# First cross-attention batch's keys, scores and exponentials issued in the self-attention block; context transposed on the host; index weights computed in the value-gate products

## The diff under test

- The index weights are put beside the value gate's (`NVG = 256 + 4` columns): stage `a_vg` makes one 260-column product per 128 tokens, early in the batch, in place of `b_vg` and of the 4-column products in `a_ik`. The weight chunks are reordered to match, the second one being these 520 columns.
- The host hands over the context transposed; the PE transposes of `x_ct` and `c_ct` go, and the context's low half is made on POOL instead of DVE.
- The self block's list gets batch 0's mask term (`x_ng`), key blocks (`x_kb`), logits (`x_l`), masked logits (`x_s`) and exponentials (`x_e`); `CROSS_ORDER` loses their `c_` twins. The tiles and semaphores for them move to `Shared`; some share memory with tiles of the self block.
- The fetches of context 1, mask 1, the group probabilities and the down projection's weights are issued at the end of the self block's SP queue, not at the start of the cross block's.
- Both lists are reordered throughout.

```diff
-NIDX = HI * D + 2 * D + HI
+NIDX = HI * D + 2 * D
+NVG = G * D + HI
@@ self_attention, PE @@
                 elif kind == "a_ik":
-                    project(fa.bank(s)[:, 0:L], weight(O_IDX, NIDX, HI * D, P), lambda m, c: xnt[m][:, k % 2, c, :], CT)
-                    for t in range(T):
-                        ins = project(fa.bank(s)[:, L + t * HI:L + (t + 1) * HI],
-                                      lambda m, c: xnt[m][:, k % 2, c, t * P:(t + 1) * P],
-                                      weight(O_IDX, NIDX, HI * D + 2 * D, HI), CT)
-                    fa.filled(ins, s)
+                    fa.filled(project(fa.bank(s)[:, 0:L], weight(O_IDX, NIDX, HI * D, P),
+                                      lambda m, c: xnt[m][:, k % 2, c, :], CT), s)
-                elif kind == "b_vg":
+                elif kind == "a_vg":
+                    t, = a
...
+                    fb.filled(project(fb.bank(s)[:, 0:NVG], lambda m, c: xnt[m][:, k % 2, c, t * P:(t + 1) * P],
+                                      weight(O_VG, NVG, 0, NVG), CT), s)
+                if kind == "x_l":
+                    f, t = a
+                    pe.wait_ge(both.kbd_ready[f], 1)
+                    pe.wait_ge(both.qx_ready, f + 1)
...
+                    for n, (m, o) in enumerate(PRODUCTS):
+                        for half, name in enumerate(names):
+                            rows = slice(half * HC * DX, (half + 1) * HC * DX)
+                            ins = mm(fa.bank(name)[:, 0:HC * LC], both.qx[m][rows, f, t * P:(t + 1) * P],
+                                     both.kbd[o][rows, f, :, :].rearrange("p j n -> p (j n)"),
+                                     n == 0, n == len(PRODUCTS) - 1)
-                elif kind == "x_ct":
-                    pe.wait_ge(both.ctx_in, 16)
-                    fa.wait_free(pe, s)
-                    for c in range(CT):
-                        ins = nc.tensor.transpose(fa.bank(s)[:, c * LC:(c + 1) * LC], both.cin[0:LC, c * P:(c + 1) * P],
-                                                  idn[0:LC, 0:LC])
-                    fa.filled(ins, s)
@@ self_attention, ACT @@
+                elif kind == "x_e":
+                    i, t = a
+                    fa.wait_drained(act, ("l", 0, i, t))
+                    for h in range(i * HC, (i + 1) * HC):
+                        ins = nc.scalar.activation(both.lm[:, t, h, :], both.lm[:, t, h, :], ACT.Exp,
+                                                   bias=both.nmx[:, t, h:h + 1], scale=-1.0,
+                                                   accum_out=both.sm[:, t, h:h + 1])
+                    ins.then_inc(both.exp_done, 1)
@@ self_attention, DVE @@
+                elif kind == "x_s":
+                    f, t, lower = a
...
+                        dve.wait_ge(both.next_split, -(-T * HX * LC // NEXT_CH))
...
+                    for j in range(HC):
+                        h = i * HC + j
+                        ins = nc.vector.tensor_tensor_reduce(
+                            out=both.lm[:, t, h, :], in0=fa.bank(s)[:, j * LC:(j + 1) * LC], in1=neg0[:, t, :],
+                            scale=-1.0, scalar=HIGHEST, op0=ALU.add, op1=ALU.min, accum_out=both.nmx[:, t, h:h + 1])
@@ SELF_ORDER, the end (after) @@
+    x_s.3.0.0.1 x_q.3.1 b_t.3.5.1 b_e.3.7 x_l.3.0.0 b_o.3.4 b_t.3.6.0 b_h.3.3 b_t.3.6.1 x_s.3.0.1.0 b_g.3.4 x_kb.3.1
+    b_n.3.7 x_e.3.0.0 x_e.3.0.1 x_l.3.0.1 b_o.3.5 b_g.3.5 x_e.3.1.0 x_s.3.0.1.1 b_t.3.7.0 x_s.3.1.0.0 b_h.3.4
+    x_e.3.1.1 x_l.3.1.0 b_o.3.6 b_t.3.7.1 x_s.3.1.0.1 b_g.3.6 b_h.3.5 b_g.3.7 x_s.3.1.1.0 x_l.3.1.1 b_h.3.6
+    w_next.3.4 x_e.3.2.0 b_o.3.7 b_h.3.7 b_w1a.3 x_s.3.1.1.1 x_e.3.2.1 x_e.3.3.0 b_w0.3 x_e.3.3.1 b_w1b.3
@@ cross_and_feed, SP @@
-            sp.wait_ge(both.next_split, N_NEXT)
-            sp.dma_start(dn_raw, w2[:, O_DN:N_W2]).then_inc(down_in, 16)
-            sp.dma_start(gpt[0:LC, :], gp[0]).then_inc(gp_in, 16)
-            fetch_context(1)
@@ host @@
-    split["gp"] = split["gp"].transpose(0, 2, 1)
+    split["gp"], split["ctx"] = split["gp"].transpose(0, 2, 1), split["ctx"].transpose(0, 2, 1)
```

More of the change, by code:

```diff
@@ L37 @@
 O_IDX = 0
-O_PJ = O_IDX + CT * NIDX
-O_VG = O_PJ + CT * G * NPJ
-O_OG = O_VG + CT * G * D
+O_VG = O_IDX + CT * NIDX
+O_PJ = O_VG + CT * NVG
+O_OG = O_PJ + CT * G * NPJ
 O_WO = O_OG + CT * H * D
@@ new lines @@
+    b_pj.0.2.1 b_n.0.1 b_m.0.2.1 a_si.1.0 a_th.1.0.0 b_t.0.0.0 a_ns.2.0 b_t.0.0.1 a_wt.1 a_vg.1.1 b_pj.0.3.0
+    b_kx.0.2 b_m.0.3.0 a_s0.1.0 a_th.1.0.1 b_s.0.3 b_qx.0.2 b_e.0.2 b_m.0.3.1 a_s0.1.1 b_o.0.0 a_ns.2.1 b_g.0.0
+    b_t.0.1.0 a_s0.1.2 a_ns.2.2 b_n.0.2 a_ns.2.3 a_s0.1.3 b_t.0.1.1 b_m.0.4.0 b_pj.0.3.1 b_s.0.4 b_h.0.0 b_m.0.4.1
+    b_n.0.3 b_e.0.3 b_pj.1.0.0 b_e.0.4 b_g.0.1 b_o.0.1 a_si.1.1 a_m0.1.0 b_t.0.2.0 b_m.0.5.0 b_m.0.5.1 b_s.0.5
+    b_n.0.4 b_t.0.2.1 a_th.1.1.0 b_kx.0.3 b_qx.0.3 b_pj.1.0.1 b_g.0.2 b_h.0.1 a_s1.1.0 a_th.1.1.1 b_e.0.5 a_s1.1.1
@@ new lines @@
+    a_ns.2.4 b_m.0.6.0 b_o.0.2 a_r0.1.0 b_t.0.3.0 b_t.0.3.1 b_n.0.5 b_m.0.6.1 b_s.0.6 b_t.0.4.0 a_m0.1.1 a_s1.1.2
+    b_og.1.0 a_r0.1.1 b_s.0.7 b_h.0.2 b_kx.1.0 b_m.0.7.0 a_norm.2 b_m.0.7.1 b_t.0.4.1 b_o.0.3 b_g.0.3 b_e.0.6
+    a_s1.1.3 b_o.0.4 b_g.0.4 a_m1.1.0 a_r1.1.0 b_n.0.6 b_h.0.3 a_m1.1.1 a_m0.1.2 a_r1.1.1 b_n.0.7 b_pj.1.1.0
+    b_pj.1.1.1 b_e.0.7 a_m1.1.2 a_r0.1.2 b_t.0.5.0 a_r1.1.2 a_m0.1.3 a_m1.1.3 a_r0.1.3 b_t.0.5.1 b_h.0.4 a_r1.1.3
+    a_m0.1.4 b_og.1.1 b_t.0.6.0 b_o.0.5 b_g.0.5 b_t.0.6.1 a_m1.1.4 a_r1.1.4 b_og.1.2 a_r0.1.4 a_m0.1.5 b_qx.1.0
@@ new lines @@
+    b_t.1.4.0 a_r0.2.3 b_o.1.2 a_r1.2.0 b_m.1.7.1 a_m1.2.1 b_h.1.1 b_s.1.7 a_xn.3 b_g.1.3 b_t.1.4.1 b_h.1.2
+    b_pj.2.1.0 b_o.1.3 b_e.1.6 b_o.1.4 a_r1.2.1 b_e.1.7 b_n.1.6 b_h.1.3 b_g.1.4 a_m1.2.2 b_pj.2.1.1 b_t.1.5.0
+    a_m0.2.4 a_r1.2.2 b_n.1.7 b_t.1.5.1 a_m1.2.3 a_xt.3 b_og.2.1 b_pj.2.2.0 b_qx.2.0 b_g.1.5 b_kx.2.0 a_r0.2.4
+    b_h.1.4 b_o.1.5 a_m0.2.5 b_t.1.6.0 a_r1.2.3 b_t.1.6.1 a_ik.3 b_t.1.7.0 a_m1.2.4 b_qx.2.1 a_r0.2.5 a_r1.2.4
+    a_vg.3.0 a_m1.2.5 b_h.1.5 a_m0.2.6 a_r0.2.6 a_r1.2.5 b_t.1.7.1 b_pj.2.2.1 a_m1.2.6 b_g.1.6 a_m0.2.7 a_wt.3
@@ new lines @@
+    b_qx.3.0 b_e.2.7 b_pj.3.1.1 a_r1.3.2 b_o.2.4 b_t.2.5.0 b_g.2.4 a_m1.3.3 b_n.2.7 a_r1.3.3 b_t.2.5.1 a_m0.3.5
+    b_og.3.0 a_r0.3.5 a_m1.3.4 b_h.2.4 b_o.2.5 b_h.2.5 b_g.2.5 b_pj.3.2.0 a_m0.3.6 x_ns.3.3 a_r0.3.6 b_kx.3.1
+    b_t.2.6.0 b_pj.3.2.1 a_m0.3.7 b_qx.3.1 a_r1.3.4 a_m1.3.5 b_t.2.6.1 x_norm.3 b_t.2.7.0 b_og.3.1 b_t.2.7.1
+    x_ns.3.4 b_o.2.6 a_r0.3.7 b_g.2.6 b_s.3.0 b_h.2.6 b_og.3.2 a_r1.3.5 b_o.2.7 b_mk.3.0 b_m.3.0.0 a_m1.3.6 b_s.3.1
+    b_m.3.0.1 a_r1.3.6 a_m1.3.7 b_e.3.0 a_r1.3.7 b_mk.3.1 b_g.2.7 b_m.3.1.0 b_h.2.7 b_og.3.3 b_s.3.2 b_n.3.0
@@ L200, with self_attention @@
 assert sum(s[0] == "b_o" for s in SELF_ORDER) == B * G * T
-def self_attention(nc, keep, both, x, w1, k1, rope, ident, w2, ctxt, mask, k2, batches=B):
+def self_attention(nc, keep, both, x, w1, k1, rope, ident, w2, ctxt, gp, mask, k2, batches=B):
     x1, idn, w2_raw, wh, wl, xn = both.x1, both.idn, both.w2_raw, both.wh, both.wl, both.xn
@@ L266, in pair, with key_blocks, logits @@
             return [(kind, *s[1:], half) for half in range(2)]
+        def key_blocks(unit, c):
+            for half in "hl":
+                ins = unit.tensor_tensor(
+                    both.kbd[half][:, c, :, :],
+                    both.kr[half][:, c, :].bitcast(F).unsqueeze(1).broadcast_to([P, HC, LC]),
+                    both.cst[:, K_BD:K_BD + HC].unsqueeze(2).broadcast_to([P, HC, LC]), ALU.mult)
+            ins.then_inc(both.kbd_ready[c], 1)
+        def logits(s):
+            return [("l", 0, s[2] * (HPT // HC) + half, s[3]) for half in range(HPT // HC)]
         fb = Fills(psb[0:6], full[0:6], free[0:6],
-                   [n for s in stages if s[0] in ("b_vg", "b_og", "b_pj", "b_kx", "b_qx", "b_s", "b_t", "b_o", "b_w0", "b_w1a")
+                   [n for s in stages if s[0] in ("a_vg", "b_og", "b_pj", "b_kx", "b_qx", "b_s", "b_t", "b_o", "b_w0", "b_w1a")
                     for n in (pair("s", s) if s[0] == "b_s" else [s])])
         fa = Fills(psb[6:8], full[6:8], free[6:8],
-                   [n for s in stages if s[0] in ("a_xt", "a_iq", "a_ik", "a_si", "x_ct", "x_xt", "x_kv", "x_q")
-                    for n in (pair("si", s) if s[0] == "a_si" else [s])])
+                   [n for s in stages if s[0] in ("a_xt", "a_iq", "a_ik", "a_si", "x_xt", "x_kv", "x_q", "x_l")
+                    for n in (pair("si", s) if s[0] == "a_si" else logits(s) if s[0] == "x_l" else [s])])
         CH, BY_DVE = 1024, (0, 1, 2, 3)
@@ L279, in self_attention @@
                                                      g1t[:, :, :].rearrange("p a b -> p (a b)")) for n in range(2)]
-        chunks = [(O_IDX, O_PJ)] + [(o, min(CH, N_W1 - o)) for o in range(O_PJ, N_W1, CH)]
+        chunks = [(O_IDX, O_VG), (O_VG, O_PJ - O_VG)] + [(o, min(CH, N_W1 - o)) for o in range(O_PJ, N_W1, CH)]
         def halved_chunks(eng, n):
@@ L321, in _ @@
                 sp.wait_ge(made, batches)
```

(131 more changed lines are left out.)

292 lines of the change are left out of this document (112 added, 180 removed).

## The program it belongs to

```python
# x (32,256,256), ctx (32,120,256), group_prob (32,256,120), mask (32,256,120)
def self_attention(x):                    # 16 query heads, 4 kv heads, D=64
    q, k, v = rope(x@Wq), rope(x@Wk), x@Wv
    v = v * sigmoid(x@Wvg + bvg)                    # value gate
    qI, kI = x@Wqi, x@Wki                           # index queries and keys
    wI = sigmoid(x@Wwi)                             # (L,4): index weights
    I = einsum('lh,lhs->ls', wI, sigmoid(qI.kI + bi))
    idx = top_k(I, 64)
    out = softmax(q.k[idx]/8) @ v[idx] * sigmoid(x@Wog + bog)
    return out @ Wo
def cross_attention(x, ctx):              # 16 heads of 16
    q, k, v = x@wq + bq, ctx@wk + bk, ctx@wv + bv
    a = softmax(q.k/4 + (mask-1)*1e9) * group_prob
    return (a @ v) @ wo + bo
def ffn(x):                               # 8 experts of 128, top 2 of 2 groups
    return sum_e w_e * ((silu(x@g_e) * (x@u_e)) @ d_e)
x = x + self_attention(ln(x)); x = x + cross_attention(ln(x), ctx); x = x + ffn(ln(x))
```

## The kernel as it stood

| what | value |
|---|---|
| median of 3 runs | 422.11 us (420.49 to 422.63) |
| the profiled execution, its own time | 422.11 us |
| its span on the slowest core | 420.3 us (cores 415.5 to 420.3) |
| PE / DVE / ACT / POOL busy | 91% / 83% / 63% / 49% |
| granted TensorE clock, mean of that core | 0.947 |
| HBM traffic over the span | 30 GB/s |

### Profiler output for the unedited kernel

The page is one execution under the profiler, slowest core; times in us unless marked ns, Lnnn a source line. Parts: engine busy times, 40 slices in busy tenths (PEclk is TensorE's granted clock), DMA queues, the critical chain, the costliest instruction groups (busy, mean ns, idle before and its releaser), DMA issues. The chain is left out here.

```text
span 420.3 us, 10044 instructions; the slowest of 8 cores (415.5 to 420.3 us)
## 1 busy us (share of the span) xinstructions
PE 381.1 (91%) x3096; PEld 329.7 (78%) x3096; DVE 347.2 (83%) x1429; ACT 263.5 (63%) x860; POOL 207.2 (49%) x347
## 2 busy tenths in 40 slices
PE   0688799999999999999999965977999899999897
PEld 0577788879888889878887763955998698899896
DVE  3589979999989978898987597687999698998593
ACT  2654388854887557877699938556547466674132
POOL 2247275982768645587385952622055206206114
PEclk9879699999999999999999995596999899999999
DMA  7930300002000200000100022010000000000000
GB/s 204 316 99 2 77 1 2 2 2 76 2 2 0 77 3 2 2 1 2 32 25 0 2 81 68 13 46 4 13 25 13 28 13 26 25 3 2 27 2 25
DMA packets 9852, 14.13 MB, mean 34 GB/s; under 512 B 3976, under 2 KB 7368, under 8 KB 9672
## 3 DMA queue, kind: packets, MB, share of 16 engines
q1 hardware_dynamic: 9800, 13.49, 11.1%
HBM read 11.70 MB, written 1.05 MB: 30 GB/s over the span
## 5 line engine op out<-in xcount | busy, mean ns | idle before, releaser
L411 POOL TENSOR_TENSOR s_sm<-s_sm,s_rinv 128x512 f32<-128x512 f32 x64 | 65.1, 1040 | 26.7 <-DVE s_rinv L826 26.6
L558 ACT ACTIVATE s_sm<-s_sm,s_nm 128x256 f32<-128x256 f32 x128 | 63.4, 506 | 4.9 <-DVE s_nm L817 4.9
L1448 ACT ACTIVATE w_raw<-w_raw,x_nmx 128x120 f32<-128x120 f32 x128 | 48.6, 383 | 12.2 <-DVE x_nmx L1689 12.2
L817 DVE CUSTOM_DVE_ANT_0 s_sm<-s_ps,s_mb 128x256 f32<-128x256 f32 x128 | 48.1, 418 | 9.1 <-PE s_ps L858 3.6
L1833 PE MATMUL x_ps<-x_x2th,wh 128*128 128x256 f32 (+1 forms) x136 | 41.0, 302 | 1.8 <-DVE x_x2tl L1556 1.7
L572 ACT ACTIVATE s_pt<-s_ps 128x512 f32<-128x512 f32 x64 | 36.9, 595 | 7.8 <-PE s_ps L1035 7.7
L1833 PE MATMUL x_ps<-x_x2th,wl 128*128 128x256 f32 (+1 forms) x136 | 38.8, 285 | 0.0
L1833 PE MATMUL x_ps<-x_x2tl,wh 128*128 128x256 f32 (+1 forms) x136 | 38.6, 284 | 0.0
L1035 PE MATMUL s_ps<-idn,s_sm 128*128 128x128 f32 x256 | 37.3, 276 | 0.0
L1392 POOL TENSOR_TENSOR x_hrl<-x_hf,x_hrh 128x256 fp32r<-128x256 f32 x32 | 22.8, 738 | 26.7 <-ACT x_hrh L1504 26.5
L1689 DVE CUSTOM_DVE_ANT_0 w_raw<-x_ps,x_neg 128x120 f32<-128x120 f32 x128 | 28.2, 278 | 8.4 <-PE x_ps L1896 8.2
(11 more groups left out here) (228 smaller groups left out, 1288.5 us busy)
## 6 DMA issues: line engine op xcount, KB each, us to landing
w_raw<-in_w SPq DMA_DIRECT2D x8, 385.0 KB, 4.5
s_sm<-in_w SPq DMA_DIRECT2D x3, 512.0 KB, 9.1
s_pt<-in_w SPq DMA_DIRECT2D x2, 512.0 KB, 8.4
s_g1t<-in_w SPq DMA_DIRECT2D x2, 512.0 KB, 10.2
w_raw<-in_w SPq DMA_DIRECT2D x1, 1024.0 KB, 5.6
x<-in_x SPq DMA_DIRECT2D x1, 768.0 KB, 13.5
x_kbd<-front_r SPq DMA_DIRECT2D x48, 15.0 KB, 1.8
out_dram<-x_ob SPq DMA_DIRECT2D x3, 256.0 KB, 2.2
```

The costliest lines, as they stand in the source:

```text
L411: nc.gpsimd.tensor_tensor(two, two, rinv[:, u % DEEP, 2 * j:2 * j + 2].unsqueeze(2) .broadcast_to([P, 2, L]), ALU.mult).then_inc(pr_ready[ ...
L558: ins = nc.scalar.activation(sm[:, u % DEEP, h, :], sm[:, u % DEEP, h, :], ACT.Exp, bias=nm[:, u % DEEP, h:h + 1], scale=-1.0, accum_out=r ...
L817: ins = nc.vector.tensor_tensor_reduce(out=sm[:, u % DEEP, h, :], in0=fb.bank(s)[:, i * L:(i + 1) * L], in1=mb[:, t, :], scale=-SCALE, sca ...
L1448: ins = nc.scalar.activation(lm[:, t, h, :], lm[:, t, h, :], ACT.Exp, bias=nmx[:, t, h:h + 1], scale=-1.0, accum_out=sm[:, t, h:h + 1])
```

## Measured

Run time went down by 2.7%.

| what | before | after |
|---|---|---|
| median | 421.40 us of 4 runs | 410.22 us of 4 runs (409.50 to 410.33) |
| ratio of after to before | | 0.9727, 95% interval 0.9691 to 0.9763 |
| the profiled execution, its own time | 422.11 us | 410.33 us |
| its span, slowest core (all cores) | 420.3 us (415.5 to 420.3) | 408.5 us (405.6 to 408.5) |
| PE / DVE / ACT / POOL busy | 91 / 83 / 63 / 49% | 91 / 85 / 65 / 52% |

The kernel is faster by 2.7%, 11.5 us of 421.4. The mean core span is 417.5 us for the kernel before (72 cores) and 406.8 us for the changed kernel (32 cores, 405.5 to 408.5). Lines and windows are those of core 3 unless another core is named.

What follows compares the result with a forecast made beforehand. TensorE, busy 91% of the span, was taken as the bound. Terms: 5.0 - 1 + 15.0 - 2 - 5 = 12 us off 422.1, so 410.0 us, range 402.5 to 419.0.

Steps and rivals of the forecast that it cites:

- The index weights' products: Self block: 48 four-column matmuls over four batches, about 0.105 us each, go from stretches TensorE fills; 5.0 us gained.
- A loss of 1 us at the start: Kernel start: first scores wait for a 260-column product and a second weight chunk; about 1 us lost.
- 15.0 us to be had where the blocks meet: Block meeting, 240 to 270 us: 7.8 us TensorE idleness and about 7.2 us of half clock could be regained.
- 2 left over: Block meeting: 2 us of the 15.0 us left for the change of blocks and its clock.
- 5 us of stretch in the self block: Self block's tail: batch 0's exponentials move onto a nearly full scalar engine; 5 us lost.
- The strongest way to a slower kernel: Tail bound by scalar engine grows 9 us, products' gain lost, clock still falls: 426 us; chance of slower 0.08.

## Afterwards

### Why the prediction was right

The kernel went from 421.4 to 410.2 us, and 410.0 had been forecast. The cause has two parts. TensorE lost 48 small matmuls, worth 5.1 us: with them put back alone the ratio to the kernel before was 0.9847 and not 0.9727. And batch 0's cross-attention scores were made before the two program blocks meet, so that TensorE found work at once where it had stood and then run at half clock: with the scores behind the meeting again, and the cross block's list as it was before, the ratio was 0.9908, 7.6 us more, give or take 2.3 (the two intervals added in squares). The two sum to 12.7 us, against 11.5 measured; with both undone, what was left of the change made the cores 1.3 to 2.4 us slower than before, so no gain is left for it.

Means of the eight cores of one execution, in us (six cores in the last row):

| kernel | first output of batch 0 added | self block ends | first transposes behind it |
|---|---|---|---|
| before | 100.1 | 246.1 | 260.4 |
| changed | 99.0 | 248.4 | 250.1 |
| changed, small products back | 102.3 | 253.4 | 255.0 |
| changed, scores and cross list back | 98.6 | 244.6 | 255.2 |
| changed, both back | 101.8 | 250.9 | 261.8 |

Term by term:

- **The index weights' products, 5.0 us forecast: right, 5.1 us measured.** The price came from their spacing, 0.105 us, and not from the four columns, and it was taken in full because TensorE had no idle time there (busy 149.99 of 150 us from 50 to 200 us). The rival, that scalar and vector engine pace the tail and the products hide behind them, would have left the time at 410 to 411 us; it was 414.4 and 415.4. The Trainium skill, "TensorE: Matmul & The Clock Gate", section "LDWEIGHTS (loading the stationary operand)", gives a load's time as its columns divided by 1.2, in ns, which is 107 ns for 128 columns; this trace agrees, with starts 0.11 us apart.
- **A loss of 1 us at the start, since the first scores wait for a wider product: about 2 us in the mean core.** With the products put back, the first batch's output is added at 102.3 us in the mean core, against 100.1 in the kernel before. On the slowest core it is 101.8 us in both, but there the kernel before had started at a granted clock of 0.89 in its first 50 us. How much of the 2.2 us is the wait for the wider product, and how much the new order of the first 100 us, no run separates.
- **15.0 us to be had where the blocks meet (7.8 of idleness, 7.2 of half clock), 2 left over: the first wait was sized right, the rest not.** TensorE stood 1.85 us at the change of blocks (2 forecast). From the end of the self block to the first transposes it was 14.3 us before and 1.8 us after. But it was taken that idleness and half clock would then be gone, and they came back later: TensorE stood 3.35 us at 257 us and ran at a clock of 0.50 in 260 to 270. This is a collision that the change made. The vector engine's normalisation of batch 1 now meets a GpSimd subtraction of 128x2048 that it used to precede; one instruction of 0.40 us took 4.76 us. With that subtraction cut into four, the kernel took 407.3 us, ratio 0.9667: 2.5 us of the gain had been given back there.
- **5 us of stretch in the self block, because the scalar engine is full: the size was met, the cause was wrong, and that is luck.** With the small products put back the block ends 5.2 us later than before on the slowest core (253.0 against 247.8 us) and 7.3 us later in the mean core, of which 2.2 us stand at the first output already. But the scalar engine did its 32 exponentials beside the last output products, ending 0.9 us after TensorE, and of TensorE's waits from 200 us to there the profile puts 0.3 us down to it. Most of the stretch is there without any score: with both parts undone the block ends 4.8 us later than before, so that part belongs to the rest of the change, presumably to the new list of the self block. The scores add 2.5 us to that (253.4 against 250.9), or 3.7 us where the small products are gone (248.4 against 244.6), and the logits' own matmuls are 3.4 us (24, six in 0.85 us). These matmuls had no term in the forecast: moved from one block to the other they cost in the first what they no longer cost in the second. TensorE's wait of 2.10 us in the tail is for GpSimd's normalised probabilities; without any score in the tail it was 2.65 us.

The ledger, forecast first, then the slowest core, then the mean core: products 5.0, 5.1 and 5.1; start -1, 0 and -2.2; the meeting 13, 11.6 and 12.7 (what is left of 11.5 us in time and 10.5 us in span when the others are taken off); stretch -5, -5.2 and -5.1. The total came out within 1 us partly because misses cancel: the collision costs 2.5 us that were not in the sum; of the 12.5 us by which the slot at the meeting shrank, 3.4 us came with the rest of the change and not with the scores; and the stretch was booked to an engine that hardly held TensorE up.

The strongest way to a slower kernel, a tail bound by the scalar engine at 426 us, did not come about: batch 0's exponentials found room from 231.9 to 248.6 us, where the scalar engine was busy 8.88 and 9.57 of 10 us.

What stays open: what in the rest of the change costs the 4.8 us, what the new order of the cross block is worth by itself, and why the small products cost 7 to 8 us of core span and not 5.2 once the scores are back behind the meeting. With the scores taken out, the self block's list has a gap after 230 us where they had been put. With both parts undone, the clock in 240 to 250 was 0.55 on one core and its block ended at 253.4 us, while it was 0.93 on another whose block ended at 249.7 us. That the gap lets the clock fall fits, but no run filled the gap with other work.

### What to carry to other kernels

A product of 4 columns cost 0.11 us here, nearly as much as one of 256 or 260 (0.12 us); if its stationary operand is loaded for another product anyway, put its columns there. Where two phases meet, what fills the wait must be ready before the meeting and must be TensorE work. Its worth is at most the wait plus what the half clock behind it takes, and less by what the moved work costs where it goes: here the slot shrank from 14.3 to 1.8 us and the kernel gained 11.5 us with the small products' 5.1 us among them. Compare all cores before a stretch of one core is explained: on the slowest core the self block ended as before, in the mean core 2.2 us later. Having moved work forward, look through the first microseconds behind the meeting for pairs on the vector engine and GpSimd that now run at the same time, and cut a long GpSimd instruction into parts if one of them feeds TensorE.

### What the runs showed of the hardware

- A GpSimd instruction can hold a vector-engine instruction out for its whole length. Two normalisations (SBUF to SBUF, one input, float32, 128x256) took 0.72 us together when they came first, 5.08 us when they met a GpSimd subtraction of 4.52 us, and 1.73 us when that was four of about 1.27 us. The Trainium skill, "SBUF — State Buffer", section "SBUF: two separate sides", says that the port pair shared by the two engines is an exclusive lock held for the whole instruction; these runs agree, with 4762 ns, 1366 ns and 401 to 447 ns for the same instruction. The section gives the pair to whichever instruction starts first; by the recorded starts that was the vector engine's (254.46 us, GpSimd's 254.55), and it was still the one held, so the order of two such close starts does not tell which will wait. The profile counts the hold as busy time of the vector engine: it reads 9.47 of 10 us in 250 to 260 of the changed kernel, and TensorE's wait behind it is put down to "issue", so neither the busy share nor the waits name it. The mean of one shape in two kernels does.
- Vector instructions with one input in PSUM and one in SBUF went on beside the same GpSimd subtraction: in the kernel before, three of 120x512 took 1.87 us from 264.80 us, 0.62 us each, while the subtraction ran from 265.23.
- Behind the same wait the granted clock can differ by core. With the scores put back behind the meeting, TensorE stood 2.65 us at 230 to 233 us, and over 230 to 250 us the clock was 0.96 on two cores of one execution and 0.74 on another. The cores spanned 408.8 to 415.8 us, and the time, that of the slowest of eight, took the high end: 4.8 us more than the changed kernel in the mean core, 7.6 us in the measured ratio.
